# A decoder layer on eight cores: the second feed-forward weight is rounded by POOL, and the queues are laid out anew

## The chip, the cores and the metric

One Trainium2 chip, eight NeuronCores. Each core runs the same program on two of the sixteen sequences; nothing is exchanged between cores. The time is that of the slowest core, in microseconds, measured on the device. TensorE is called PE, VectorE DVE, ScalarE ACT, GpSimd POOL and SyncE SP, as in the profile.

## The reference, cut to what matters

Three blocks, each followed by a residual sum and a layer norm: a guided sum over the trajectory of the last 8 differences, a causal cross-attention of 16 heads against a context, and a feed-forward block with quantised weights and activations. The change touches the weight quantisation of the last block.

```python
def weight_quant(w):
    scale = 1.0 / jnp.clip(jnp.mean(jnp.abs(w)), 1e-05)
    return jnp.clip(jnp.round(w * scale), -1, 1) / scale

h = bit_linear(x, w1)                 # x: (.., 256, 512), w1: (2048, 512)
h = depthwise_conv1d(h, conv_w, conv_b)   # three taps along the sequence
h = silu(h)
y = bit_linear(h, w2)                 # w2: (512, 2048)
x = layernorm(x + y)
```

## The kernel before, in words

A core works on two sequences, 0 and 1, one behind the other but overlapped. In each the rows are 2 tiles of 128; the model width is 4 tiles, the hidden width 16. Every engine has its own queue: a list of calls in the order written by hand in the program, and semaphores between them. Nothing moves past a waiting call on its engine. So the order of the calls is part of the kernel, and the change rewrites much of it on all five queues.

The stages, with the names of the calls:

- Trajectory block: `differences`, `diff_high`, `diff_low`, `traj_dots`, `traj_exp`, `traj_window`, `traj_sum`, `traj_out`, `traj_norm`. Numbers are split into a high and a low fp16 part, the low part by DVE or POOL (`split_low`, `ctx_low`, `att_low`).
- Projections: `proj_k`, `proj_v`, `proj_x1T` (transposes of the block's input), `proj_q`, and `heads_k`, `heads_q` (transposes by heads, evicted by `heads_even` on ACT and `heads_odd` on DVE).
- Attention in 8 units, four for each sequence: `att_scores` (PE), `att_max` and `att_negmax` (DVE), `att_maxT` (PE), `att_rowmax` (ACT), `att_shifted` (PE), `att_exp` (ACT), `att_values` (PE), `att_evict` (ACT), `att_outT` (PE), `att_norm` (DVE), `att_high` (ACT), `att_low` (POOL), then `out_proj` (PE, which needs `att_low` of two units for each of its halves), `mid_sum`, `mid_moments` (DVE), `rstd_mid` (POOL), `mid_norm` (ACT) and `mid_scales` (DVE).
- Feed-forward up: `x_ints`, `x_high` (ACT), `x_low` (DVE), `x_transposed`, then `ffn_up(c, j)` for j in 0..7, each evicted by `up_centre` (ACT, middle tap) and `up_sides` (DVE, the two side taps, four instructions), `silu` by groups of four tiles.
- Feed-forward down: `hid_max` (DVE), `hid_maxT` (PE), `hid_scales` (DVE), `diag_row` (PE), `hid_row` (ACT), `hid_mult` (three groups of sequence 1 and two of sequence 0 on DVE, the rest on POOL), `hid_wide` (ACT), `ffn_down(f, grp)` (PE), `last_sum`, `last_moments` (DVE), `rstd_last` (POOL), `last_norm` (ACT), `store_out` (SP).

The two feed-forward weights come in fp32 in eight pieces of 128x2048 (m = 0 to 3 for the first weight, 4 to 7 for the second, a quarter of it each), into the four buffers `raw`. For each weight:

- `weight_mean(m)` on ACT sums the absolute values; `weight_sum(i)` on DVE and PE adds them up; `weight_scale(i)` on DVE gives the factor in `wsc` and raises `w_v[i]` to `WV_SCALE`.
- `quantise(m)` on ACT multiplies by the factor and rounds to int8 into one of two buffers `q8` (line 540, semaphore `w_q8`).
- `quantise(m)` on DVE clamps to -1 and 1 and writes fp8 into `w1` or `w2` (line 919, semaphore `w_q`).

`ffn_up` with j == 0 waits for `w_q` of 4, and `ffn_down` with grp == 0 for `w_q` of 8:

```python
if grp == 0:
    pe.wait_ge(w_q, 8)
```

`stage(k)` on SP loads a piece when its buffer is free: after `split_low` of the attention weight that was there before, or for the second weight after `w_q8`. The bank `ps_z` is shared in turn by `att_maxT`, `att_outT` and `weight_sum`; its order is in `Z_USES`, so that `att_maxT(5)` waits for `weight_scale(1)`.

Of the kernel before, what the change touches and what calls it, by code (L numbers as in the profile page):

```python
# [32 lines left out]
def decoder_layer(nc, x, xn, ctxT, G, WqT, WkT, WvT, WpT, biases, w1T, cw, cb, w2T,  # L33
# [13 lines left out]
    with ExitStack() as ctx:  # L47
# [147 lines left out]
        w_sum, w_q8, w_q, w_v, w_pe, tap_v = (sem("w_sum"), sem("w_q8"), sem("w_q"), sems("w_v"), sems("w_pe"),  # L195
# [90 lines left out]
        WV_SUM, WV_SCALE = 1, 3  # L286
        Z_SUMS = [0, 3]
# [20 lines left out]
        def _(sp):  # L308
            def stage(k):
# [7 lines left out]
                else:  # L317
                    sp.wait_ge(w_q8, k - 7)
# [48 lines left out]
            load_masks()  # L367
            load_ctx(1)
            load_biases()
            stage(1)  # L370
# [18 lines left out]
        def _(pool):  # L389
# [45 lines left out]

            def att_low(u):
# [51 lines left out]
            unit_half()  # L488
# [4 lines left out]
            weights(0)  # L493
            split_low(1)
            rstd_traj(0)
            weights(1)
# [9 lines left out]
            rstd_mid(0, 1)  # L506
            att_low(4)
            att_low(5)
            att_low(6)
# [4 lines left out]
            hid_mult(0, 3)  # L514
            hid_mult(1, 3)
# [6 lines left out]
        def _(act):  # L522
# [13 lines left out]
            def quantise(m):  # L536

                act.wait_ge(w_v[m // 4], WV_SCALE)
                wait(act, w_q, m - 1)
                act.activation(q8[m % 2], raw[m % RAW], ACT.Identity, scale=wsc[:, 4 + m // 4:5 + m // 4]  # L540
                               ).then_inc(w_q8, 1)
# [63 lines left out]
            def proj_high(kind, b, t):  # L605

                if kind == "x":
                    act.wait_ge(b_pe[b], PART[kind] + t + 1)
                    copy(x1T[b][:, 0, 2 * t:2 * t + 2], ps_t[b][:, t].rearrange("p (t s) -> p t s", t=2)
# [135 lines left out]
            guide_parts()  # L745
            diff_high(0)
# [9 lines left out]
            ctx_high(1)  # L756
            split_high(0)
            bias_high()
            window_high(0)
            own_high(1)  # L760
            traj_exp(1)
            weights_high(1)
            split_high(1)
            split_high(2)
            split_high(3)
            traj_norm(0)
            window_high(1)
            proj_high("k", 0, 0)
            proj_high("k", 0, 1)
            weight_mean(0)  # L770
            proj_high("x", 0, 0)
            proj_high("x", 0, 1)
            heads_even("k", 0, 0)
            weight_mean(1)
            heads_even("k", 0, 1)
            proj_high("k", 1, 0)
            traj_norm(1)
            proj_high("k", 1, 1)
            heads_even("k", 1, 0)
            weight_mean(2)  # L780
            weight_mean(3)
            proj_high("q", 0, 0)
            proj_high("q", 0, 1)
            heads_even("k", 1, 1)
            heads_even("q", 0, 0)
            heads_even("q", 0, 1)
            proj_high("x", 1, 0)
            proj_high("x", 1, 1)
            att_rowmax(0)
            att_exp(0, 0)  # L790
# [9 lines left out]
            quantise(2)  # L800
            att_rowmax(2)
            proj_high("q", 1, 0)
            proj_high("q", 1, 1)
            att_evict(1)
            att_exp(2, 0)
            att_exp(2, 1)
            heads_even("q", 1, 0)
# [3 lines left out]
            att_high(0)  # L811
            heads_even("q", 1, 1)
            att_exp(3, 0)
            att_exp(3, 1)
            att_evict(2)
            att_high(1)
# [88 lines left out]
        def _(dve):  # L905
# [7 lines left out]
            def quantise(m):  # L913
# [3 lines left out]
                if m >= 4:  # L917
                    dst, src = w2[:, 4 * (m - 4):4 * (m - 4) + 4, :], src.rearrange("p (t n) -> p t n", t=4)
# [961 lines left out]
```

## Time and profile before

| | us |
|---|---|
| median of 3 runs | 236.74 (235.94 to 237.32) |
| the profiled execution, its own time | 235.1 |
| its longest span (core 5) | 233.3 |
| spans of the eight cores | 227.6 to 233.3 |
| busy on core 5: PE, DVE, ACT, POOL | 188.0, 154.3, 151.4, 55.6 |

The span runs from the first to the last instruction of a core. Busy shares are means over stages with different limits, and PE's busy time counts matmuls at whatever clock was granted. The profile shows core 5, the slowest one.

### The profile page before, as it was taken

How to read it: one execution, taken by the hardware profiler on the slowest of the kernel's cores; microseconds unless marked ns; L12 is line 12 of the kernel's file. 1: busy time of each engine (PE TensorE's matmuls, PEld its weight loads, DVE VectorE, ACT ScalarE, POOL GpSimd, SP SyncE). 2: the span in 40 equal slices, each digit the busy share in tenths (PEclk: the TensorE clock that was granted, in tenths of full speed). 3: DMA queues.
4: the chain of work that ended last, by engine and by line, in shares of the span. 5: the costliest groups of instructions: out<-in, count | busy, mean ns of one | idle time of the engine just before them, and what ended most of it. 6: DMA issues, size and time to landing. Idle time of an engine off the chain costs nothing.

```text
span 233.3 us, 3873 instructions; the slowest of 8 cores (227.6 to 233.3 us)
## 1 busy us (share of the span) xinstructions
PE 188.0 (81%) x1490; PEld 120.5 (52%) x1490; DVE 154.3 (66%) x300; ACT 151.4 (65%) x215; POOL 55.6 (24%) x85
## 2 busy tenths in 40 slices
PE   0358479999999989999999799999865995197470
PEld 0245344576475755647655487765653894033230
DVE  0666858246513565675567863778799999997952
ACT  3444969573865632798997758887688458570552
POOL 0221585991810000000223000104400003401432
PEclk9999679999999985999999959999997999559996
DMA  5999945315050000059600000000000000000022
GB/s 140 301 261 272 276 162 181 117 63 180 4 174 8 0 0 3 0 195 313 217 0 4 0 3 0 4 0 3 0 0 0 3 1 0 0 3 0 0 90 90
DMA packets 9026, 17.89 MB, mean 77 GB/s; under 512 B 1064, under 2 KB 2600, under 8 KB 8496
## 3 DMA queue, kind: packets, MB, share of 16 engines
q1 hardware_dynamic: 9008, 17.65, 23.8%
q8 instruction: 12, 0.20, 0.3%
q14 instruction: 6, 0.05, 0.1%
HBM read 16.60 MB, written 1.05 MB: 76 GB/s over the span
## 4 chain that ended last, share of the span: by engine, by line
PE 65%; DVE 22%; ACT 5%; DMA 3%; issue 2%; SPq 1%; POOL 0%; DVEq 0%; POOLq 0%
DVE work L1131 7%; PE ps_o L1578 5%; PE ps_y L1436 5%; PE ps_f L1640 5%; PE ps_y L1535 4%; PE ps_f L1659 4%; DMA work<-in_xn 3%; DVE parts L1140 3%; DVE parts L1157 3%; PE ps_f L1608 2%; PE ps_f L1457 2%; PE ps_o L1418 2%; PE ps_x L1608 2%; PE ps_z L1418 2%; PE ps_f L1366 2%; PE ps_x L1366 2%
## 5 line engine op out<-in xcount | busy, mean ns | idle before, releaser
L440 POOL TENSOR_TENSOR parts<-oT,parts 128x256 f16<-128x256 f32 x8 | 6.2, 784 | 83.4 <-ACT parts L524 83.4
L1068 DVE TENSOR_REDUCE nmax<-ps_x 128x2 f32<-128x512 f32 (+1 forms) x24 | 15.9, 685 | 9.9 <-PE ps_x L1511 5.1
L448 POOL TENSOR_TENSOR work<-work,on 128x1024 f32<-128x1024 f32 x3 | 8.1, 2698 | 42.3 <-ACT on L524 42.3
L1131 DVE SCALAR_TENSOR_TENSOR work<-ps_f,taps,work 128x255 f32<-128x255 f32 x32 | 13.7, 476 | 6.6 <-ACT work L698 6.2
L394 POOL TENSOR_TENSOR sm<-sm,halves 128x1 f32<-128x1 f32 (+1 forms) x14 | 10.6, 756 | 31.2 <-DVE sm L946 21.5
L1640 PE MATMUL ps_f<-ctxb,w 128*128 128x256 f16 x128 | 15.2, 273 | 2.9 <-DVE work L1131 2.9
L534 ACT ACTIVATE junk8a<-rawb 128x2048 int8<-128x2048 f32 x8 | 15.2, 1900 | 2.7 <-DMA rawb<-in_w1T 2.7
L1659 PE MATMUL ps_f<-w,work 128*128 128x512 fp8e4 x32 | 10.1, 486 | 7.9 <-ACT work L524 7.9
L540 ACT ACTIVATE q8a<-rawb,wsc 128x2048 int8<-128x2048 f32 x8 | 15.7, 1991 | 0.0
L1640 PEld LDWEIGHTS ps_f<-ctxb,w 128*128 128x128 fp8e4 x128 | 12.1, 98 | 5.4 <-DVE work L1131 3.4
L1140 DVE TENSOR_REDUCE parts<-work 128x256 f32<-128x3072 f32 (+1 forms) x4 | 14.5, 3674 | 0.0
L1436 PE MATMUL ps_y<-parts,wv 128*128 128x256 f16 x96 | 11.9, 273 | 0.0
L524 ACT ACTIVATE work<-parts 128x1024 bf16<-128x1024 int8 x8 | 8.5, 1057 | 4.2 <-DVE parts L1157 3.9
L919 DVE TENSOR_SCALAR w<-q8a 128x2048 fp8e4<-128x2048 int8 x8 | 9.6, 1208 | 1.9 <-ACT q8a L540 1.9
L698 ACT ACTIVATE work<-ps_f,cbc,taps 128x256 f32<-128x256 f32 x16 | 8.1, 558 | 4.2 <-PE ps_f L1640 4.2
L1659 PEld LDWEIGHTS ps_f<-w,work 128*128 128x128 bf16 x32 | 3.7, 120 | 13.5 <-ACT work L524 8.1
L1659 PE MATMUL ps_x<-w,work 128*128 128x512 fp8e4 x32 | 7.3, 380 | 4.2 <-ACT work L524 4.2
L645 ACT ACTIVATE pt<-ps_y 128x512 f32<-128x512 f32 x12 | 7.1, 594 | 5.0 <-PE ps_y L1548 3.3
L1535 PE MATMUL ps_y<-nmr,selc 16*128 16x128 bf16 x96 | 9.8, 224 | 0.4 <-ACT nmr L524 0.4
L645 ACT ACTIVATE qkn<-ps_y 128x512 f32<-128x512 f32 x12 | 7.1, 594 | 4.5 <-PE ps_y L1557 2.8
L705 ACT ACTIVATE work<-work 128x1024 f32<-128x1024 f32 x8 | 8.5, 1056 | 2.5 <-DVE work L1131 2.3
L1640 PE MATMUL ps_x<-ctxb,w 128*128 128x256 f16 x64 | 8.6, 301 | 1.7 <-ACT ctxb L524 1.7
(267 smaller groups left out, 491.4 us busy)
## 6 DMA issues: line engine op xcount, KB each, us to landing
rawb<-in_w1T SPq DMA_DIRECT2D x4, 1024.0 KB, 5.4
rawb<-in_w2T SPq DMA_DIRECT2D x4, 1024.0 KB, 6.5
xin<-in_x SPq DMA_DIRECT2D x2, 512.0 KB, 7.5
work<-in_xn SPq DMA_DIRECT2D x2, 512.0 KB, 8.8
ctxb<-in_ctxT SPq DMA_DIRECT2D x2, 512.0 KB, 9.9
rawb<-in_WkT SPq DMA_DIRECT2D x1, 1024.0 KB, 12.7
rawb<-in_WvT SPq DMA_DIRECT2D x1, 1024.0 KB, 9.4
rawb<-in_WqT SPq DMA_DIRECT2D x1, 1024.0 KB, 12.9
```

Source lines behind the costliest of these rows:

```text
L394: return tt(dst, src, halves[:, e * TT:e * TT + src.shape[1]], ALU.pow)
L534: act.activation(junk8[m % 2], raw[m % RAW], ACT.Abs, accum_out=msum[:, m:m + 1]).then_inc(w_sum, 1)
L540: act.activation(q8[m % 2], raw[m % RAW], ACT.Identity, scale=wsc[:, 4 + m // 4:5 + m // 4]).then_inc(w_q8, 1)
L645: act.activation(pt[u % 2][:, s], ps_y[:, (3 * u + s) % 2], ACT.Exp, scale=HEAD_SCALE).then_inc(d_e, 1)
L1068: dve.tensor_reduce(dst, ps_x[:, (3 * u + s) % 2].rearrange("p (g k) -> p g k", g=heads), AX.X, ALU.max).then_inc(d_mx, 1)
L1131: last = stt(dst, src, taps[:, ht, tap:tap + 1], dst, ALU.mult, ALU.add)
L1140: dve.tensor_reduce(hm[c][:, half], h[c][:, groups].rearrange("p t s -> p s t"), AX.X, ALU.max, apply_absolute_value=True).then_inc(f_mx[c ...
L1436: last = mm(o, wv[:, l, kt, f], cT[b][:, r, kt], start=False, stop=(kt, i) == (DT - 1, 2))
L1535: mm(dst, selc[:, row:row + 1].to_broadcast([16, P]), nmr[:, u % 2], start=start, stop=False, skip_group_check=True)
L1578: last = mm(ps_o[32 * g:32 * g + 32, o + T * P:o + S], w, e, start=T == 0, stop=T == 1)
L1640: last = mm(banks[j % len(banks)][:, i * S:(i + 1) * S], w1[:, kt, ht * P:(ht + 1) * P], xqT[c][:, part, kt], start=(kt, part) == (0, 0), ...
L1659: last = mm(ps_c[f][:, t], hq[f][:, ht, t * P:(t + 1) * P], w2[:, ht], start=ht == 0, stop=ht == HT - 1)
```

## The change

Four pieces of the second weight (m = 4 to 7) leave ACT. POOL multiplies by the factor and takes the minimum with 1, then takes the maximum with -1 and adds the rounding constant 1.5 x 2^23, in place in `raw`, each pass in four instructions of 128x512. DVE subtracts the constant and writes fp8. The first weight stays as it was. A further wait (`v_pe`) is put before the copy of x1's transpose. The calls are in another order on every queue.

```diff
+        MAGIC = 1.5 * 2 ** 23
+        ON_POOL = [4, 5, 6, 7]
...
+        def rounded(m):
+
+            return (w_q, m + 1) if m in ON_POOL else (w_q8, sum(1 for n in range(m + 1) if n not in ON_POOL))
...
+            def round_weights(m):
+
+                n = sum(1 for i in range(m) if i in ON_POOL)
+                pool.wait_ge(w_v[m // 4], WV_SCALE)
+                v = raw[m % RAW].rearrange("p (k c) -> p k c", k=4)
+                for k in range(4):
+                    last = ts(v[:, k], v[:, k], wsc[:, 4 + m // 4:5 + m // 4], 1.0, ALU.mult, ALU.min)
+                last.then_inc(w_rp, 1)
+                pool.wait_ge(w_rp, n + 1)
+                for k in range(4):
+                    last = ts(v[:, k], v[:, k], -1.0, MAGIC, ALU.max, ALU.add)
+                last.then_inc(w_rd, 1)
...
             def quantise(m):
 
-                dve.wait_ge(w_q8, m + 1)
-                dst, src = w1[:, m % 4, :], q8[m % 2]
+                dst = w1[:, m % 4, :] if m < 4 else w2[:, 4 * (m - 4):4 * (m - 4) + 4, :]
+                if m in ON_POOL:
+                    dve.wait_ge(w_rd, sum(1 for i in range(m + 1) if i in ON_POOL))
+                    src = raw[m % RAW]
...
+                if m in ON_POOL:
+                    ts(dst, src, MAGIC, None, ALU.subtract, saturate=False).then_inc(w_q, 1)
+                else:
+                    ts(dst, src, -1.0, 1.0, ALU.max, ALU.min, saturate=False).then_inc(w_q, 1)
```

The order of the calls, where the text speaks of it. SP, the loads:

```diff
             load_x(0)
+            load_taps()
+            load_biases()
             load_x(1)
+            load_window()
+            stage(1)
+            load_masks()
             load_ctx(0)
-            load_taps()
-            load_window()
             stage(0)
...
             stage(2)
             stage(3)
+            load_ctx(1)
             stage(4)
+            stage(6)
             stage(5)
-            stage(6)
             stage(7)
+            stage(9)
             stage(8)
             stage(10)
-            stage(9)
             stage(11)
```

POOL:

```diff
             rstd_mid(0, 0)
             rstd_mid(0, 1)
+            round_weights(4)
+            round_weights(5)
             att_low(4)
             att_low(5)
+            round_weights(6)
             att_low(6)
             att_low(7)
             rstd_mid(1, 0)
             rstd_mid(1, 1)
             hid_mult(0, 2)
             hid_mult(0, 3)
+            round_weights(7)
             hid_mult(1, 3)
```

ACT: `bias_high()` goes ahead of `diff_high(0)`; `quantise(4)` to `quantise(7)` are gone; `weight_mean(3)` stands right before `heads_even("q", 0, 1)` and `att_rowmax(0)`; `mid_norm(0, 1)` right behind `mid_norm(0, 0)`, ahead of `att_exp(4, 1)`; `hid_row(0)` behind `up_centre(1, 3)` instead of `up_centre(1, 7)`.

DVE, the end:

```diff
             up_sides(1, 0)
+            hid_scales(0)
             up_sides(1, 1)
             up_sides(1, 2)
             up_sides(1, 3)
-            hid_scales(0)
             up_sides(1, 4)
+            hid_mult(0, 0)
             up_sides(1, 5)
+            hid_mult(0, 1)
             up_sides(1, 6)
             up_sides(1, 7)
-            hid_mult(0, 0)
-            hid_mult(0, 1)
+            quantise(7)
             hid_max(1, 0)
             hid_max(1, 1)
             hid_scales(1)
+            hid_mult(1, 0)
             last_sum(0, 0)
-            last_sum(0, 1)
-            hid_mult(1, 0)
             hid_mult(1, 1)
             hid_mult(1, 2)
             last_moments(0, 0)
+            last_sum(0, 1)
             last_moments(0, 1)
```

Earlier on DVE `quantise(7)` stood between `mid_moments(1, 0)` and `mid_sum(1, 1)`, `quantise(6)` right behind `quantise(5)`; now `quantise(6)` is behind `up_sides(0, 3)`.

PE:

```diff
-            heads_q(0, 1, 0)
-            heads_q(0, 1, 1)
             proj_x1T(1, 0)
             att_scores(0, 0)
+            att_scores(0, 1)
+            heads_q(0, 1, 0)
+            att_scores(0, 2)
+            heads_q(0, 1, 1)
             proj_x1T(1, 1)
-            att_scores(0, 1)
-            att_scores(0, 2)
...
             ffn_up(0, 3)
             att_outT(7)
+            ffn_up(0, 4)
             out_proj(1, 0)
             out_proj(1, 1)
-            ffn_up(0, 4)
...
             ffn_up(1, 2)
+            hid_maxT(0)
             ffn_up(1, 3)
-            hid_maxT(0)
+            diag_row(0)
             ffn_up(1, 4)
             ffn_up(1, 5)
             ffn_up(1, 6)
             ffn_up(1, 7)
-            diag_row(0)
             ffn_down(0, 0)
             ffn_down(0, 1)
             ffn_down(0, 2)
             hid_maxT(1)
+            diag_row(1)
             ffn_down(0, 3)
-            diag_row(1)
```

## Rows read from the trace of the kernel before

**Rows 1.** The cores: span and mean granted TensorE clock.
```profile
core 3: 232.5 us, clock 0.923
core 5: 233.3 us, clock 0.919
```

**Rows 2.** Busy time by stretch, core 3, then core 5; PEclk is the granted clock.
```profile
core 3: us, PE busy (x) PEld busy (x) DVE busy (x) ACT busy (x) POOL busy (x), PEclk, DMA share, GB/s
82.00:94.00 12.00, 11.36 (x125) 7.28 (x123) 9.41 (x21) 5.46 (x11) 0.00 (x0) 1.00 0.01 1
...
82.00:94.00 12.00, 11.36 (x94) 6.41 (x92) 7.28 (x15) 3.52 (x7) 0.00 (x0) 0.72 0.01 1
130.00:142.00 12.00, 10.53 (x99) 7.55 (x96) 8.71 (x22) 8.69 (x13) 0.00 (x0) 0.72 0.01 1
```

**Rows 3.** Busy time by stretch, core 5, later stretches, same columns.
```profile
180.00:200.00 20.00, 15.47 (x133) 13.45 (x131) 19.61 (x39) 11.31 (x21) 3.50 (x2) 0.93 0.00 1
...
204.00:212.00 8.00, 8.00 (x28) 3.35 (x27) 6.55 (x2) 4.47 (x5) 0.00 (x0) 0.68 0.01 2
```

**Rows 4.** The chain that ended last: start us, us, what.
```profile
165.04 1.76 PE ps_f L1640 x16
...
178.42 7.18 DVE parts L1140 x2
...
203.38 8.18 PE ps_f L1659 x24
```

**Rows 5.** Timeline of POOL: start, us, instruction, [idle before <-releaser].
```profile
127.93 0.19 POOL L418 TENSOR_TENSOR sm<-sm 128x1 f32<-128x1 f32 x1
148.24 1.07 POOL L440 TENSOR_TENSOR parts<-oT,parts 128x256 f16<-128x256 f32 x1 [20.12 <-ACT parts L524]
...
196.50 4.66 POOL L448 TENSOR_TENSOR work<-work,on 128x1024 f32<-128x1024 f32 x2 [28.43 <-ACT on L524]
```

**Rows 6.** The costliest groups: the scaling on ACT, busy us, mean ns, idle before.
```profile
L540 ACT ACTIVATE q8a<-rawb,wsc 128x2048 int8<-128x2048 f32 x8 | 15.7, 1991 | 0.0
```

**Rows 7.** Waits of PE in 77 to 168 us: total, times, longest.
```profile
PE ps_z L1520 <- DVE wsc L930: 1.5, 1, 1.5
```

**Rows 8.** Groups of POOL by shape: busy us, mean ns of one, idle before.
```profile
L476 POOL TENSOR_TENSOR wp<-rawb,wp 128x512 f16<-128x512 f32 x4 | 4.5, 1156 | 0.1
L416 POOL TENSOR_SCALAR sm<-mv 128x1 f32<-128x1 f32 x8 | 1.7, 218 | 0.0
...
L468 POOL CAST identh<-ident 128x128 f16<-128x128 f32 x1 | 0.3, 289 | 0.1
```

**Rows 9.** Groups of DVE by shape: its tensor_scalar on fp32, same columns.
```profile
L1151 DVE TENSOR_SCALAR keys<-ident,sm 128x128 f32<-128x128 f32 x4 | 1.0, 284 | 0.1
...
L1175 DVE TENSOR_SCALAR x<-x,gsm 128x512 f32<-128x512 f32 x1 | 0.5, 487 | 0.0
```

**Rows 10.** Lines 448 and 1157: ns min/median/max, first and last start.
```profile
L448 POOL TENSOR_TENSOR work<-work,on x3: 2340/2359/3394, 196.5 to 215.0; 128x1024 f32<-128x1024 f32 x3
...
L1157 DVE TENSOR_TENSOR parts<-work,on x5: 1209/1215/3373, 200.7 to 219.4; 128x1024 int8<-128x1024 f32 x5
```

**Rows 11.** Timeline of DVE around the second half of the out projection.
```profile
163.80 1.22 DVE L919 TENSOR_SCALAR w<-q8a 128x2048 fp8e4<-128x2048 int8 x1
165.07 0.69 DVE L1096 TENSOR_TENSOR xin<-ps_x,x 128x512 f32<-128x512 f32 x1
...
167.88 1.78 DVE L1131 SCALAR_TENSOR_TENSOR work<-ps_f,taps,work 128x255 f32<-128x255 f32 x4 [0.98 <-ACT work L698]
```

**Rows 12.** Timeline of DVE and POOL near the end.
```profile
192.28 0.68 DVE L1146 TENSOR_REDUCE sm<-ps_f 128x2 f32<-128x512 f32 x1
...
193.92 3.46 DVE L1131 SCALAR_TENSOR_TENSOR work<-ps_x,taps,work 128x255 f32<-128x255 f32 x8
...
213.29 0.48 DVE L1151 TENSOR_SCALAR keys<-ident,sm 128x128 f32<-128x128 f32 x2
...
215.04 3.39 POOL L448 TENSOR_TENSOR work<-work,on 128x1024 f32<-128x1024 f32 x1 [13.88 <-ACT on L524]
```

**Rows 13.** Timeline of PE at the first attention unit.
```profile
84.87 0.39 PE L1535 MATMUL ps_y<-nmr,selc 16*128 16x128 bf16 x4 [0.36 <-ACT nmr L524]
```

More of the change, by code:

```diff
@@ L536, in quantise @@
             def quantise(m):
+                n = sum(1 for i in range(m) if i not in ON_POOL)
                 act.wait_ge(w_v[m // 4], WV_SCALE)
-                wait(act, w_q, m - 1)
-                act.activation(q8[m % 2], raw[m % RAW], ACT.Identity, scale=wsc[:, 4 + m // 4:5 + m // 4]
+                if n > 1:
+                    act.wait_ge(w_q, [i for i in range(m) if i not in ON_POOL][n - 2] + 1)
+                act.activation(q8[n % 2], raw[m % RAW], ACT.Identity, scale=wsc[:, 4 + m // 4:5 + m // 4]
                                ).then_inc(w_q8, 1)
@@ L745, in _ @@
             guide_parts()
+            bias_high()
             diff_high(0)
@@ L799, in _ @@
             quantise(1)
-            quantise(2)
-            att_rowmax(2)
+            att_high(0)
             proj_high("q", 1, 0)
             proj_high("q", 1, 1)
+            att_rowmax(2)
+            quantise(2)
+            att_exp(2, 0)
             att_evict(1)
-            att_exp(2, 0)
+            heads_even("q", 1, 0)
             att_exp(2, 1)
-            heads_even("q", 1, 0)
             att_exp(2, 2)
@@ L820, in _ @@
             att_rowmax(4)
+            att_high(1)
+            att_high(2)
             weight_mean(5)
-            att_high(2)
             att_high(3)
@@ L1250, in _ @@
             proj_low("x", 1, 1)
+            att_norm(0)
+            weight_scale(0)
             att_max(2, 1)
             att_max(2, 2)
+            quantise(0)
             att_negmax(2)
-            att_norm(0)
-            weight_scale(0)
+            quantise(1)
             att_max(3, 0)
-            att_max(3, 1)
-            quantise(0)
-            quantise(1)
-            quantise(2)
             proj_low("q", 1, 0)
             proj_low("q", 1, 1)
-            scaled_taps()
+            att_max(3, 1)
             att_max(3, 2)
             att_negmax(3)
+            heads_odd("q", 1, 0)
             att_norm(1)
-            heads_odd("q", 1, 0)
+            heads_odd("q", 1, 1)
+            quantise(2)
             att_max(4, 0)
@@ L1288, in _ @@
             att_max(6, 2)
+            att_negmax(6)
+            att_norm(4)
             att_max(7, 0)
             x_low(0)
-            att_negmax(6)
-            att_norm(4)
             quantise(3)
@@ L1296, in _ @@
             att_negmax(7)
+            att_norm(5)
             up_sides(0, 0)
-            att_norm(5)
             quantise(4)
+            quantise(5)
             up_sides(0, 1)
@@ L1745, in _ @@
             att_shifted(2, 0)
+            heads_q(1, 0, 0)
+            heads_q(1, 0, 1)
             att_shifted(2, 1)
-            heads_q(1, 0, 0)
             att_shifted(2, 2)
             att_outT(1)
-            heads_q(1, 0, 1)
             heads_q(1, 1, 0)
+            heads_q(1, 1, 1)
+            att_scores(4, 0)
             att_maxT(3)
@@ L1761, in _ @@
             att_values(3)
-            heads_q(1, 1, 1)
             att_maxT(4)
```

188 lines of the change are left out of this document (89 added, 99 removed).

## The prediction

> **What bounds the kernel now.** I read the spans of the cores first [rows 1]: the metric is the slowest core, and the eight lie between 227.6 and 233.3 us. The profiled execution took 235.1 us, 1.8 above its longest span; the median of the runs, 236.74, is 1.6 above it. I forecast a difference on this trace and add it to the median. Next the busy time by stage on core 5: up to about 166 us PE is nearly full (10.53 of 12 us even in its weakest stretch, 130:142 [rows 2]); in 180:200 VectorE is, with 19.6 of 20 us, against 11.3 of ScalarE [rows 3]. The chain that ended last says the same: at 165.04 it is on PE, at 178.42 on VectorE (the maximum of the hidden rows), and at 203.38 PE takes over with 24 matmuls of the down projection, 8.18 us [rows 4]. POOL idles 28.4 us before 196.50 [rows 5].
>
> So three questions: what the freed ScalarE time is worth where PE is the bound, what the last quarter costs where VectorE is, and what the new order does to PE's gaps.
>
> **The scaling on ScalarE.** Four ACTIVATE of 1.99 us go [rows 6], 8.0 us, all between 140 and 163. They lie beside a full PE: PE's one long wait in 77 to 168 is 1.5 us for VectorE's weight scale, not for ScalarE's quantising [rows 7]. I cost the removal at nothing; the cover is PE's own work.
>
> **The same work on POOL.** Eight tensor_scalar of 128x512 fp32 a quarter, 32 in all, and no row has one. Lower end: POOL's CAST of 128 columns takes 289 ns and its tensor_scalar of one column 218, so 0.56 ns a column and 0.50 us for 512. Upper end: the two-input subtraction of 128x512, 1.16 us. I take 0.64, nearer the one-input end as one tensor is read, but not on it, as two operations are done on each column: 5.1 us a quarter (4.0 to 9.3) [rows 8]. Quarters 4 and 5 can start when the scale is ready, about 131.5, the end of that wait of PE, and end near 144, also with some 2 us of blocking; att_low(4), queued behind them, ran at 148.24 [rows 5]. At 1.16 us they would end at 152, and the out projection that needs att_low(4) and (5) ran its last half from 162. Quarter 6 stands before att_low(6) and (7), on which that half waits; from about 151 it ends near 157, at 1.16 us near 162. The cover is PE's work up to there; without it each microsecond more would count.
>
> The Trainium skill (GPSIMD Engine Reference, section Engine selection) says to keep elementwise work on VectorE and calls a one-input operation of GpSimd roughly line-rate. The same page, section Elementwise — side-by-side cycle accounting, has 1.03 cycles a column for simple bodies, at 1.2 GHz an estimated 0.44 us for 512 columns, 3.5 us a quarter without the starts; by that the sum below is the same, as no wait depends on it. No row here shows such an instruction.
>
> **VectorE's part.** Its clamp from int8, 1.21 us, becomes a subtraction from fp32. VectorE's tensor_scalar in SBUF takes 487 ns for 512 fp32 columns and 284 for 128, 0.53 ns a column, so 1.3 us for 2048 [rows 9]. The upper bound is the two-input row, 1.21 us for 1024 columns, so 2.4 us [rows 10]. I take 1.25, no change for quarters 4 to 6, which lie before 160, where VectorE has gaps (8.7 of 12 us busy in 130:142 [rows 2]).
>
> **Quarter 7 is what costs.** Before, quantise(7) ran at 163.80 while VectorE would have waited anyway: the sum that follows it started at 165.07, when the out projection ended at 165.04 [rows 11]. Now round_weights(7) stands on POOL behind hid_mult(0,2) and (0,3), and quantise(7) on VectorE behind up_sides(1,7). ffn_down(0,0) waits for all eight quarters, so PE's last stage starts no earlier than its end. Step by step, with nothing changed upstream:
> - ffn_up(0,4) now precedes the out projection, 1.76 us on PE [rows 4]. mid_sum(1,1) starts at 166.8 instead of 165.07; before, VectorE idled 0.98 us for ScalarE at 167.88 [rows 11], and that gap closes. Then the scales, the side taps and x_low in order: hid_max(0,0) starts at about 179.1 instead of 178.3. +0.8.
> - hid_max(0) 7.2 [rows 4], eight up_sides of 1.73 (3.46 for two), hid_scales 1.64 (192.28 to 193.92) [rows 12], two hid_mult of 1.2 [rows 10]. The two hid_mult now meet POOL's row of eight instructions. What such a meeting does is plain in the trace: VectorE's L1157 takes 1.21 us alone and 3.37 behind a POOL instruction, POOL's L448 2.34 alone and 3.39 behind VectorE [rows 10]. One 0.64 us instruction at a time: about 0.25 us for each, +0.5.
> - quantise(7) itself, on an engine that is the bound there: +1.25. It would start at 203.4 + 0.8 + 0.5 = 204.7.
> - Is POOL ready? hid_scales(0) ends near 189.9; diagonal row, ScalarE's copy and the start of POOL's multiply took 1.27 us in the second half (213.77 to 215.04) [rows 12]; hid_mult(0,2) and (0,3) 4.66 [rows 5]: 195.8. Eight instructions 5.1, plus 2.4 for VectorE's two: 203.3, 1.4 before VectorE asks. No wait at 0.64 us.
> PE then starts near 205.9 instead of 203.38, +2.5. It had been idle for some 8 us and began at the low clock (0.68 granted in 204:212 [rows 3], between 1.2 and 2.4 GHz); it does so again. hid_maxT(1) sits behind 24 of those matmuls, 1.5 us after VectorE was done, so both shift alike, and in the tail the exchanged last_sum and hid_mult fill the wait behind POOL. Nothing is given back there: +2.5.
>
> **The new order on PE.** heads_q(0,1,0), heads_q(0,1,1) and x1T(1,1) move from in front of the first scores into the gaps behind them. There core 5 idles several times for some 0.3 us, as at 84.87 [rows 13]. With the three (0.9 and 0.4 us of transposes, and 0.33 of waiting for a bank) behind them the first scores can start some 1.7 us earlier; the three come back in the gaps, where 0.3 us each are free, and one gap of some 0.5 us is left (ScalarE's weight_mean(3), 2.1 us, stands before heads_even(q,0,1)), so values(0) comes about 1.3 earlier. -1.3. At 130 PE waits 1.5 us for weight_scale(1) [rows 7], which is behind mid_scales(0). Now mid_norm(0,1) comes ahead of two exponentials; it can't start before POOL's rstd_mid(0,1) ends at 128.12 [rows 5], so the exponentials wait and values(4) with them, about 0.95 us of idle in front of maxT(5) and 0.3 behind, with one more scores done: -0.4. The start (the loads, Wk after Wv) I cost at nothing: it is the trajectory's chain that PE follows there, and Wk is first needed after it; the cover is gone if x or the biases land late (D).
>
> **Sum.** +2.5 - 1.3 - 0.4 = +0.8: 235.9 for the profiled execution, 236.74 + 0.8 = **237.5 us**.
>
> **Rivals.**
> *A, as above*: 0.38. Own range 235.8 to 239.0 (quantise(7) at 2.4 us adds 1.15; a longer gap at 83 takes back the 1.3).
> *B, POOL is late with quarter 7*: 0.17. At 1.16 us an instruction POOL ends at 195.8 + 9.3 + 2.4 = 207.5, 2.8 after VectorE asks: 240.3; it decides from (204.7 - 195.8 - 2.4) / 8 = 0.81 us an instruction. For it: scale, minimum and pointer operand are more than a cast. Against it: every one-input row is cheap.
> *C, the gaps of PE close and the clock stays up*: 0.33, faster. Granted clock on core 5 was 0.72 in 82:94 and in 130:142; core 3 had 1.00 in the first stretch and still ended at 232.5 [rows 1, 2]. The first is thus worth at most 0.8 to the slowest core; the second costs 12 x 0.28 = 3.4 us at most and begins after the gap at 130. Half of it with the first: -2.5 against A, 235.0; all of it, 233.3. It decides once the gaps there fall well under 1 us.
> *D, small VectorE operations held in attention, or a late start*: 0.12, slower. While POOL rounds quarters 4 and 5 the pairs of att_negmax, x_low and quantise(3) meet it, 9 operations at some 0.3 us, about half of it before PE: +1.5, 239.0. The same by the biases: bias_high now stands before diff_high(0), at the head of the first chain, and holds it if the small loads land late; I bound that by the same 1.5 us.
> The Trainium skill (SBUF — State Buffer, section Who interferes with whom) has it that whichever of the two starts first holds the shared ports for its whole instruction; by that rule each of D's meetings is a full block, and its time 239.0. The rows of L1157 and L448 agree [rows 10].
>
> **How the numbers follow.** 0.5% is 1.2 us, about what a measurement here can tell from no change. Faster than 235.5: 0.30 of C and 0.03 of A. Within: 0.22 of A, 0.03 of C. Slower: the rest of A, B and D. The range takes C's half and B's most: 233.7 to 240.2.
>
> **What would show it.** POOL's tensor_scalar of 512 columns near 640 ns; quantise(7) ending near 206 less what the front won, with the first L1659 right behind it; VectorE without idle from 168 on; ScalarE idle where it quantised. The first L1503 over a microsecond earlier, and no idle of 1.5 us at L1520. Wrong: the first L1659 behind a POOL wait (B), or already at 203 or earlier with the clock at 1.00 in 130:142 (C).

## The result: 264.35 us against 236.34, and the profile after

The changed kernel took 264.35 us (median of 4 runs) against 236.34 for the kernel before beside it. The ratio is 1.118 (95% interval 1.109 to 1.126). One of the four runs, 282.12, was in the chip's second, slower state, in which the cores of one die show a lower granted clock; it is in the median but not in the ratio. The prediction was 237.5 us with a range to 240.2, so it missed by 27 us, and by 24 from the end of the range. The profiled execution took 263.4 us, with a longest span of 261.6.

Three of the costliest groups of core 3 after (line, engine, operation, tile and shapes, count | busy us, mean ns of one | idle before). They answer to [rows 8] and [rows 6]:

```profile
L448 POOL TENSOR_SCALAR rawb<-rawb,wsc 128x512 f32<-128x512 f32 x16 | 33.6, 2118 | 3.3 <-DVE wsc L961 3.3
L452 POOL TENSOR_SCALAR rawb<-rawb 128x512 f32<-128x512 f32 x16 | 30.4, 1921 | 0.3
L948 DVE TENSOR_SCALAR w<-rawb 128x2048 fp8e4<-128x2048 f32 x4 | 6.3, 1575 | 31.1 <-POOL rawb L452 31.1
```

An instruction of `round_weights` takes 2.12 or 1.92 us, where the sum had 0.64 and its range ended at 1.16. A quarter is 16 us of POOL and not 5.1; POOL's busy time went from 55.6 to 121.4 us. The third row gives the other side: VectorE idled 31.1 us in front of its four subtractions.

The timeline of POOL on core 3 after, which answers to [rows 5] (start, us, instruction, count, [idle before <-releaser]):

```profile
127.02 9.02 POOL L448 TENSOR_SCALAR rawb<-rawb,wsc 128x512 f32<-128x512 f32 x4 [3.34 <-DVE wsc L961]
136.13 7.59 POOL L452 TENSOR_SCALAR rawb<-rawb 128x512 f32<-128x512 f32 x4
143.71 8.13 POOL L448 TENSOR_SCALAR rawb<-rawb,wsc 128x512 f32<-128x512 f32 x4
151.93 7.59 POOL L452 TENSOR_SCALAR rawb<-rawb 128x512 f32<-128x512 f32 x4
159.49 2.28 POOL L459 TENSOR_TENSOR parts<-oT,parts 128x256 f16<-128x256 f32 x2
161.75 7.92 POOL L448 TENSOR_SCALAR rawb<-rawb,wsc 128x512 f32<-128x512 f32 x4
169.75 7.58 POOL L452 TENSOR_SCALAR rawb<-rawb 128x512 f32<-128x512 f32 x4
177.30 2.27 POOL L459 TENSOR_TENSOR parts<-oT,parts 128x256 f16<-128x256 f32 x2
...
209.81 4.69 POOL L467 TENSOR_TENSOR work<-work,on 128x1024 f32<-128x1024 f32 x2 [21.30 <-ACT on L547]
214.46 8.56 POOL L448 TENSOR_SCALAR rawb<-rawb,wsc 128x512 f32<-128x512 f32 x4
223.11 7.59 POOL L452 TENSOR_SCALAR rawb<-rawb 128x512 f32<-128x512 f32 x4
```

From 127 to 179 POOL doesn't idle. att_low(4), at 148.24 before on core 5, runs at 159.49 behind quarters 4 and 5; att_low(6) and (7) run at 177.30 behind quarter 6; quarter 7 ends at 230.7. The timeline of PE shows where it waited for each of the three (same columns):

```profile
162.98 3.60 PE L1671 MATMUL ps_f<-ctxb,w 128*128 128x256 f16 x16 [13.43 <-DVE work L1162]
179.63 0.60 PE L1636 MATMUL ps_x<-bpart,bsel 8*128 8x512 f16 x1 [6.68 <-POOL parts L459]
...
232.10 7.68 PE L1690 MATMUL ps_f<-w,work 128*128 128x512 fp8e4 x24 [15.87 <-DVE w L948]
```

The first wait names VectorE's side taps. The timeline of VectorE tells why they were late: they stand behind quantise(5), and that stood 14.09 us for POOL.

```profile
159.55 1.68 DVE L948 TENSOR_SCALAR w<-rawb 128x2048 fp8e4<-128x2048 f32 x1 [14.09 <-POOL rawb L452]
...
177.37 1.68 DVE L948 TENSOR_SCALAR w<-rawb 128x2048 fp8e4<-128x2048 f32 x1 [6.87 <-POOL rawb L452]
...
230.73 1.23 DVE L948 TENSOR_SCALAR w<-rawb 128x2048 fp8e4<-128x2048 f32 x1 [8.16 <-POOL rawb L452]
```

13.4 and 6.7 are new, and of the 15.9 some 8 were there before: 28.1 us in all, against a measured difference of 28.0. That the two agree so closely is in part chance: the front's gain (next) and the loss by the lower clock behind the gaps are both inside that balance, with opposite signs. In 150:160 PE did nothing on core 3, and the granted clock was 0.58. The chain that ended last, POOL 0% before, now has POOL at 29%, from which it comes to VectorE and to PE's last stage ([rows 4]):

```profile
223.11 7.60 POOL rawb L452 x4
230.73 1.24 DVE w L948
232.10 7.68 PE ps_f L1690 x24
```

The front went better than I had it. Busy time by stretch of core 5, which answers to the second and third row of [rows 2]:

```profile
82.00:94.00 12.00, 12.00 (x123) 7.41 (x121) 7.81 (x19) 8.49 (x14) 0.00 (x0) 1.00 0.01 1
130.00:142.00 12.00, 11.60 (x136) 8.63 (x134) 8.46 (x17) 7.38 (x15) 11.91 (x7) 1.00 0.01 2
```

PE has no gap left in 82:94, and the granted clock is 1.00 in both stretches on all eight cores. Before, it was 0.72 in 82:94 on cores 0, 1 and 5 and 1.00 on the other five, and 0.72 to 0.78 in 130:142 on all eight. The last instruction of weight_scale(1) started at 126.1 instead of 131.2 on core 5, at 126.7 instead of 129.0 on core 3. The clock is rival C, in the front; it was there and was paid back several times over.

### The profile page after: what moved, and what is told of

Read it like the earlier page. It is cut to its first block, busy times and chain, and to the rows that moved or that the text cites. A ratio compares the mean times of both kernels' runs of the same rounds, so it can differ in the third digit from the quotient of the medians.

```text
span 261.6 us, 3901 instructions; the slowest of 8 cores (258.8 to 261.6 us)
## 1 busy us (share of the span) xinstructions
PE 187.3 (72%) x1490; PEld 119.5 (46%) x1490; DVE 154.2 (59%) x300; ACT 143.0 (55%) x211; POOL 121.4 (46%) x117
## 4 chain that ended last, share of the span: by engine, by line
PE 48%; POOL 29%; DVE 11%; ACT 5%; DMA 3%; issue 2%; SPq 1%; DVEq 0%; POOLq 0%; ACTq 0%
POOL rawb L448 13%; POOL rawb L452 12%; PE ps_y L1467 4%; DMA work<-in_xn 3%; PE ps_f L1690 3%; PE ps_f L1639 2%; PE ps_o L1449 2%; PE ps_z L1449 2%; PE ps_f L1488 2%; PE ps_x L1671 2%; PE ps_x L1397 2%; PE ps_f L1397 2%; PE ps_x L1639 2%; POOL parts L459 2%; POOL work L467 2%
## 5 line engine op out<-in xcount | busy, mean ns | idle before, releaser
L448 POOL TENSOR_SCALAR rawb<-rawb,wsc 128x512 f32<-128x512 f32 x16 | 33.6, 2118 | 3.3 <-DVE wsc L961 3.3
L452 POOL TENSOR_SCALAR rawb<-rawb 128x512 f32<-128x512 f32 x16 | 30.4, 1921 | 0.3
L1671 PE MATMUL ps_f<-ctxb,w 128*128 128x256 f16 x128 | 17.6, 299 | 17.3 <-DVE work L1162 17.3
L400 POOL TENSOR_TENSOR sm<-sm,halves 128x1 f32<-128x1 f32 (+1 forms) x14 | 9.7, 695 | 42.1 <-DVE sm L977 31.1
L459 POOL TENSOR_TENSOR parts<-oT,parts 128x256 f16<-128x256 f32 x8 | 7.9, 1005 | 41.8 <-ACT parts L547 41.8
L948 DVE TENSOR_SCALAR w<-rawb 128x2048 fp8e4<-128x2048 f32 x4 | 6.3, 1575 | 31.1 <-POOL rawb L452 31.1
L467 POOL TENSOR_TENSOR work<-work,on 128x1024 f32<-128x1024 f32 x3 | 8.1, 2707 | 33.9 <-ACT on L547 33.9
L1671 PEld LDWEIGHTS ps_f<-ctxb,w 128*128 128x128 fp8e4 x128 | 13.5, 109 | 21.1 <-DVE work L1162 17.9
L1690 PE MATMUL ps_f<-w,work 128*128 128x512 fp8e4 x32 | 9.6, 466 | 15.9 <-DVE w L948 15.9
L575 ACT ACTIVATE xin<-xin,sm 128x512 f32<-128x512 f32 x8 | 6.5, 810 | 18.4 <-POOL sm L424 18.4
L1467 PEld LDWEIGHTS ps_y<-parts,wv 128*128 128x128 f16 x96 | 8.7, 98 | 1.9
```

The source lines that it names most:

```text
L448: last = ts(v[:, k], v[:, k], wsc[:, 4 + m // 4:5 + m // 4], 1.0, ALU.mult, ALU.min)
L452: last = ts(v[:, k], v[:, k], -1.0, MAGIC, ALU.max, ALU.add)
L459: tt(unit_columns(osp[b], 1, q), oT[:, u % 2], unit_columns(osp[b], 0, q), ALU.subtract).then_inc(d_ol, 1)
L467: tt(v, v, sc2[f][:, None, :].to_broadcast([P, HG, S]), ALU.mult).then_inc(f_hm[f], 1)
L1467: last = mm(o, wv[:, l, kt, f], cT[b][:, r, kt], start=False, stop=(kt, i) == (DT - 1, 2))
L1671: last = mm(banks[j % len(banks)][:, i * S:(i + 1) * S], w1[:, kt, ht * P:(ht + 1) * P], xqT[c][:, part, kt], start=(kt, part) == (0, 0), ...
```

## The experiments

Each row is the median, that of the kernel before measured beside it, and the ratio of the two with its 95% interval.

| kernel | us | before | ratio |
|---|---|---|---|
| changed kernel | 264.35 | 236.34 | 1.118 (1.109 to 1.126) |
| e1 order only | 233.91 | 235.35 | 0.995 (0.992 to 0.998) |
| e1 once more | 234.09 | 235.40 | 0.998 (0.995 to 1.000) |
| e2 old order, POOL rounds | 277.28 | 235.35 | 1.183 (1.175 to 1.191) |
| e4 quarter 7 on ScalarE | 255.37 | 235.35 | 1.089 (1.083 to 1.095) |
| e7 only quarter 7 on POOL | 243.03 | 236.50 | 1.027 (1.022 to 1.032) |
| e8 only quarter 4 on POOL | 234.12 | 236.50 | 0.989 (0.983 to 0.994) |
| e5 order only, quantise(7) early | 233.82 | 236.50 | 0.989 (0.983 to 0.995) |
| e10 multiply-then-add form | 230.46 | 235.40 | 0.980 (0.975 to 0.985) |
| e11 the same, quarter 7 early | 229.71 | 235.40 | 0.975 (0.971 to 0.979) |
| e13 new order, only quarter 5 in that form | 231.91 | 235.34 | 0.987 (0.983 to 0.991) |
| e12 old order, that form | 245.67 | 235.34 | 1.044 (1.038 to 1.049) |
| e14 old order, that form, all early | 235.44 | 235.16 | 1.002 (0.998 to 1.006) |

**Is it the order or POOL?** e1 has the new order and ScalarE back at its four calls.

```
-        ON_POOL = [4, 5, 6, 7]
+        ON_POOL = []
...      (the calls, shortened)
-            round_weights(4) ... round_weights(7)      (POOL)
+            quantise(4) ... quantise(7)                (ScalarE)
```

> The changed kernel's whole new order, with quarters 4 to 7 scaled by ScalarE and clamped by VectorE as before; POOL rounds nothing. Theory P (POOL's instructions of 1.9 to 2.1 us, not 0.64, are the loss, at three waits): the loss is gone, and what is left is the front's gain (weight_scale(1) ended 2.3 to 5 us earlier in the changed kernel than before, by core) less some 2 us for quantise(7) in its new place behind up_sides(1,7): 232 to 236 us. Theory O (the new order itself costs): above 240, with waits of several us still in front of the out projection or the down projection. Theory G (the front's gain came with the rounding, as it changes when VectorE and POOL meet): no gain in front, 238 to 239.

233.91 us: the loss is gone, theory P. Theory G falls too, as the front's gain is there without the rounding: weight_scale(1) at 126.06 on core 3, against 129.0 before. With the rounding on POOL the new order costs 30.4 us more. The next three kernels put back a part of it each. e8 puts back quarter 4 alone, e7 quarter 7 alone, e4 quarters 4, 5 and 6 (`ON_POOL = [4]`, `[7]`, `[4, 5, 6]`, the other quarters on ScalarE).

> The changed kernel with only quarter 4 rounded by POOL, in POOL's idle stretch ahead of att_low(4); the others scaled by ScalarE. Theory P: 127 + 16.6 = 143.7 us, before ScalarE's part for att_low(4) is there (near 148), so even at the full price the quarter is covered: 233 to 235 us, no change to the order-only kernel. Theory X (POOL at work slows VectorE and with it PE): 1 us or more above the order-only kernel's 233.9.

> The changed kernel with only quarter 7 rounded by POOL; 4, 5 and 6 scaled by ScalarE. Theory P with the measured price (7.9 to 8.6 + 7.6 us for a quarter, not 5.1): POOL is done with hid_mult(0,3) near 195, with the quarter near 211, the subtraction takes 1.3 to 1.7 us, and the down projection starts near 213 instead of 202.2 in the order-only kernel: 243 to 245 us. Theory 'the waits add up through a lower clock or through other work held back': further from it than 1.5 us, on either side.

> The changed kernel with quarter 7 alone back on ScalarE (behind att_high(7)) and clamped by VectorE at the changed kernel's place. Theory P, by places: the last wait (PE idle 15.9 us ahead of the down projection, of which about 8 were there before) goes and the two in attention stay. Down projection at 203.4 + 20.5 (shift of the out projection) + 2 = 226 instead of 232.1: 258 us. If the down projection's late start comes from the attention's delay alone, quarter 7 changes nothing: 263 to 264. If the last wait is most of it: under 252.

Quarter 4: +0.2 us on 233.91. POOL on core 3 of e8:

```profile
125.52 9.02 POOL L448 TENSOR_SCALAR rawb<-rawb,wsc 128x512 f32<-128x512 f32 x4 [3.34 <-DVE wsc L961]
134.63 7.60 POOL L452 TENSOR_SCALAR rawb<-rawb 128x512 f32<-128x512 f32 x4
144.25 1.27 POOL L459 TENSOR_TENSOR parts<-oT,parts 128x256 f16<-128x256 f32 x1 [2.03 <-ACT parts L544]
```

The full 16.7 us lie in POOL's idle time; att_low(4) waits for ScalarE, as before, and not for POOL. Quarter 7 alone: +9.1; POOL's two groups start at 192.11 and 200.75, VectorE stands at quantise(7) from about 200.2 and idles 8.17 us, and PE's last wait is 15.88 us. Quarters 4 to 6: +21.5. That makes 30.6 for 7 and 4 to 6 together, against 30.4 for all four: the parts add up, and no further term is needed. For e4 I had expected 258 us. From the second sum of the out projection to the first down matmul I had put before's 38.3 us (core 5) plus 2; it took 38.3 on core 3.

**Why is the instruction dear?** A first list, e3_prices, gave no result: it needed a scratch tensor, for which SBUF had no room. e3 (e3_price_list) adds a list of POOL instructions behind POOL's last one, on a slot of raw weights that nothing reads any more, each waiting for the one ahead of it:

```
+                for _ in range(2):
+                    pc.link(ts(a, a, 2.0, None, ALU.mult))
+                ...      (and so on, two of each form)
```

> The kernel before with a list of POOL instructions behind POOL's last one, on a slot of the raw weights that is no longer read, where VectorE has nothing left of size to do: two each of a 128x512 fp32 two-input subtraction, a one-operation multiply, a one-operation minimum, multiply then minimum with the factor from a column (in place, and into another quarter of the slot), maximum then add, multiply then add, a copy; then multiply then add at 128 and at 2048 columns. The time of the kernel itself rises by the list's length and says nothing. Theory P1 (the second operation is what is dear): one operation 0.9 to 1.1 us, two 1.9 to 2.1. Theory P2 (minimum, maximum or the factor from a column is dear): multiply then add near 1 us, only the forms with those near 2. Theory P3 (any fp32 tensor_scalar is dear on POOL): all near 2. Theory X (contention with VectorE made it dear in the changed kernel): all under 1.2 us here.

POOL's groups by shape on core 2 (count | busy us, mean ns of one | idle before):

```profile
L495 POOL TENSOR_TENSOR rawb<-rawb 128x512 f32<-128x512 f32 x2 | 2.5, 1261 | 0.2
L497 POOL TENSOR_SCALAR rawb<-rawb 128x512 f32<-128x512 f32 x2 | 3.0, 1502 | 0.2
L499 POOL TENSOR_SCALAR rawb<-rawb 128x512 f32<-128x512 f32 x2 | 3.0, 1486 | 0.2
L501 POOL TENSOR_SCALAR rawb<-rawb,onesf 128x512 f32<-128x512 f32 x2 | 4.0, 1997 | 0.2
L503 POOL TENSOR_SCALAR rawb<-rawb 128x512 f32<-128x512 f32 x2 | 3.9, 1932 | 0.2
L505 POOL TENSOR_SCALAR rawb<-rawb 128x512 f32<-128x512 f32 x2 | 1.2, 617 | 0.2
L509 POOL COPY rawb<-rawb 128x512 f32<-128x512 f32 x2 | 1.2, 609 | 0.1
L511 POOL TENSOR_SCALAR rawb<-rawb 128x128 f32<-128x128 f32 x2 | 0.6, 298 | 0.2
L512 POOL TENSOR_SCALAR rawb<-rawb 128x2048 f32<-128x2048 f32 x1 | 1.9, 1897 | 0.1
```

In order: subtraction of two tensors 1.26 us each, a multiply alone 1.50, a minimum alone 1.49, multiply then minimum with a column's factor 2.00, maximum then add 1.93; and then multiply then add: 0.62, nearly as the copy, 0.61. The last two rows are multiply then add over 128 and 2048 columns. Theory X falls: where VectorE has nothing of size to do, the two forms of `round_weights` cost what they cost in the kernel, where the medians are 2.00 and 1.92. A meeting of the engines isn't the cause; it lengthened single instructions of the first form, up to 3.06, and its mean to 2.12. None of the other three theories holds whole either, as a multiply alone is dearer than a multiply with an add. e9 is a second list:

> A second list of POOL instructions of 128x512 fp32 behind the kernel before, two each: multiply then add with constants (0.62 us in the first list); multiply then add with the factor from a column; multiply then minimum with constants; multiply then minimum with the factor from a column; maximum then minimum; add then multiply; add alone; multiply then subtract; multiply then multiply; multiply then add into int8; and multiply then add over 2048 columns with the factor from a column. Theory 'one pair is fast, multiply then add, and every other goes by the general way': only those with that pair take 0.6 to 0.7 us, all others 1.5 to 2.0. Theory 'minimum and maximum are dear, and a missing second operation': add then multiply, multiply then subtract, multiply then multiply are fast too. Theory 'the factor from a column costs': multiply then add with it takes 1 us or more.

The timeline of POOL on core 3, two a row; between the two lies a pause of 0.09 us or less, which is taken off below:

```profile
230.19 1.48 POOL L497 TENSOR_SCALAR rawb<-rawb,onesf 128x512 f32<-128x512 f32 x2
231.76 3.96 POOL L499 TENSOR_SCALAR rawb<-rawb 128x512 f32<-128x512 f32 x2
...
239.98 3.94 POOL L503 TENSOR_SCALAR rawb<-rawb 128x512 f32<-128x512 f32 x2
244.01 1.32 POOL L505 TENSOR_SCALAR rawb<-rawb 128x512 f32<-128x512 f32 x2
245.41 3.08 POOL L507 TENSOR_SCALAR rawb<-rawb 128x512 f32<-128x512 f32 x2
248.57 3.94 POOL L509 TENSOR_SCALAR rawb<-rawb 128x512 f32<-128x512 f32 x2
252.59 1.32 POOL L511 TENSOR_SCALAR rawb<-rawb 128x512 f32<-128x512 f32 x2
254.01 1.48 POOL L513 TENSOR_SCALAR rawb<-rawb,onesf 128x512 int8<-128x512 f32 x2
```

Multiply then add with a column's factor 0.69, into int8 the same (first and last row); multiply then minimum with constants 1.93; maximum then minimum 1.93; add then multiply 0.62; add alone 1.50; multiply then subtract 1.93; multiply then multiply 0.62. So pairs made of adds and multiplies took 0.62, or 0.69 with a factor from a column; a single operation took 1.5, and a pair with a minimum, maximum or subtraction 1.93 to 2.00. The factor from a column costs 0.07. Why the pairs differ, no run shows.

**The same change in the cheap form.** e10 keeps every call where the changed kernel has it (shortened; the wait between the two passes goes with them):

```
-    ts(v[:, k], v[:, k], wsc[...], 1.0, ALU.mult, ALU.min)   x4
-    ts(v[:, k], v[:, k], -1.0, MAGIC, ALU.max, ALU.add)      x4
+    ts(v[:, k], v[:, k], wsc[...], MAGIC, ALU.mult, ALU.add) x4
-    src = raw[m % RAW]                                       (VectorE)
+    src = raw[m % RAW].bitcast(I8).rearrange("p (n f) -> p n f", f=4)[:, :, 0]
-    ts(dst, src, MAGIC, None, ALU.subtract, ...)
+    ts(dst, src, -1.0, 1.0, ALU.max, ALU.min, ...)
```

The sum with the constant (`bitcast` reads the same bytes as int8, and index 0 of each four is the lowest) holds the rounded value in its lowest byte, which VectorE clamps as it did ScalarE's int8 (for scaled weights within -128 to 127). e11 also moves round_weights(7) behind round_weights(6) and quantise(7) behind mid_moments(1,0); e5 moves quantise(7) alone, in the order-only kernel.

> The changed kernel with one thing else: POOL's eight instructions a quarter (multiply then minimum, maximum then add) become four of multiply then add (factor from a column, the rounding constant added), and VectorE clamps the lowest byte of each word, as an int8, to -1..1. The same work on the same engine at the same places; only the form differs. Theory P1' (the pair of operations sets POOL's price; multiply then add took 0.62 us in the price list): a quarter takes 2.5 us instead of 16.5, all three waits go, POOL is ready with quarter 7 near 195: as the order-only kernel, 233 to 235 us. Rival F (a factor from a column is dear too, near 2 us each, 8 us a quarter): two waits of some 3 us less than before, 243 to 250 us. Rival M (POOL's work as such hurts, by meeting VectorE): over 237.

> The multiply-then-add kernel with quarter 7 early: round_weights(7) behind round_weights(6), ahead of att_low(6), and quantise(7) on VectorE behind mid_moments(1,0). All rounding is then done ahead of the hidden rows, and nothing of it lies where VectorE is the bound: 1.2 us under the multiply-then-add kernel by my sum, 232.8 us. Rival (seen at the order-only kernel, where the same move of quantise(7) gave 0.1 us): no difference of over 0.5 us between the two.

> The new order without the rounding on POOL (as in the order-only kernel), with one call moved: VectorE's quantise(7) stands behind mid_moments(1,0), where it stood before the change, instead of behind up_sides(1,7). VectorE waits for the out projection there, 1.19 us in the order-only kernel, so the 1.2 us of the clamp go into a gap, and the down projection starts 1.2 us earlier: 0.9 to 1.3 us under the order-only kernel, 232.7 us. Rival: the clamp there delays the projection's second sum and with it the scales of batch 1, and nothing is won: 233.9.

> The order-only kernel once more, beside the multiply-then-add kernels, for the comparison under 1%: ScalarE scales all quarters, VectorE clamps. If freeing ScalarE of four ACTIVATE of 2 us is worth nothing, as I predicted, it stands within 0.5 us of the multiply-then-add kernel; if it is worth something, it is 1 us or more slower.

e10 took 230.46 us, 33.9 less than the changed kernel with the same rounding at the same places, and 2% less than the kernel before (0.975 to 0.985). POOL's mean there is 753 ns an instruction, and a quarter has four of them instead of eight; VectorE's clamp takes 1.22 us, as its subtraction did, 1.23. The price of the form, pairs and passes together, is thus the whole loss, and more: e10 is also 3.6 us under the order-only kernel beside it, which I had not expected. e11 is the fastest kernel of this study, 229.71 us, 0.75 under e10 where I had 1.2, which the two intervals don't tell apart; e5 stands 0.1 under e1, though its ratio is 0.6% lower, which leaves its size open.

Why the early quarter gives so little is in the timeline of PE of e11:

```profile
192.51 5.87 PE L1683 MATMUL ps_f<-w,work 128*128 128x512 fp8e4 x24 [2.17 <-ACT work L543]
203.86 1.12 PE L1673 MATMUL ps_x<-ident,parts 128*128 128x128 f32 x4 [5.47 <-DVE parts L1164]
```

In e10 those 24 matmuls start at 198.93. Here they start 6.4 us earlier, and then PE waits 5.47 us for VectorE's maximum of the second half. PE's start there isn't what sets the end; VectorE's row of work is.

**Where do the 3.6 us come from?** Between order-only and e10 ScalarE loses its four ACTIVATE and POOL gets 16 instructions; VectorE's clamp is the same length in both. As POOL can only lose by it, the gain is to be looked for on ScalarE. ScalarE of the order-only kernel (e1 once more), core 3, then PE of it:

```profile
140.74 2.02 ACT L561 ACTIVATE q8a<-rawb,wsc 128x2048 int8<-128x2048 f32 x1
142.63 0.25 ACT L543 ACTIVATE nmr<-ps_z 16x128 bf16<-16x128 bf16 x1
```

```profile
142.93 0.39 PE L1566 MATMUL ps_y<-nmr,selc 16*128 16x128 bf16 x4 [1.33 <-ACT nmr L543]
```

A copy of 0.25 us stands behind one of 2 us, and PE waits for the small one. In e10 the copy ran at 140.27 and PE had no gap. Then the clock: busy time in 142:150 of core 3, order-only and e10.

```profile
142.00:150.00 8.00, 7.02 (x70) 4.42 (x71) 3.76 (x6) 6.93 (x12) 1.88 (x2) 0.79 0.01 2
```

```profile
142.00:150.00 8.00, 8.00 (x113) 5.77 (x112) 5.45 (x12) 4.91 (x10) 3.34 (x5) 1.00 0.01 2
```

70 matmuls against 113; the last 0.9 us of the gap are in the first row, what else they differ by is the clock and which matmuls fall in it. The granted clock there was between 0.57 and 0.79 on the eight cores of the order-only kernel and 1.00 on all eight of e10. On core 3 the out projection's first half starts at 156.78 in the one and at 153.35 in the other, 3.4 us. e13 takes away this one ACTIVATE only (`ON_POOL = [5]` in e10); e12 and e14 ask whether the four cost anything in the old order.

> The new order with quarter 5 alone on POOL in the cheap form; quarters 4, 6 and 7 scaled by ScalarE. In the order-only kernel the ACTIVATE of quarter 5 (140.74, 1.99 us) stood ahead of the copy nmr (142.63), PE waited 1.33 us for that at 142.93, and the granted clock in 142:150 was 0.79 instead of 1.00. Theory S1 (this one ACTIVATE is nearly all that the order-only kernel lacks against the multiply-then-add kernel, 234.1 against 230.5): 230.5 to 231.5 us. Rival S2 (each of the four costs its share): 233 us or more.

231.91 us, between the two expectations, and the clock in 142:150 was 1.00 on all cores: this one carries 2.2 of the 3.6 us. The traces agree: from weight_scale(1) to the out projection's first sum it took 33.2 to 34.8 us in the order-only kernel, by core, 30.7 here and 30.0 in e10, on every core. So 0.7 of the other 1.4 lies in that stretch too; the rest isn't traced.

> The order of the kernel before, with the rounding on POOL put at the changed kernel's places (quarters 4 and 5 ahead of att_low(4), 6 ahead of att_low(6), 7 behind hid_mult(0,3)) and quantise(7) on VectorE behind up_sides(1,7). Theory P: the three waits come back whole, and start later, as the front's gain is missing: 264.35 plus 2 to 5, so 266 to 269 us, POOL's instructions again 1.9 to 2.1 us. Theory O: well under 255, as the old order hides part of it.

> The order of the kernel before with the rounding on POOL in the cheap form (multiply then add, VectorE clamps the low byte), at the places of the old-order run: quarters 4 and 5 ahead of att_low(4), 6 ahead of att_low(6), 7 behind hid_mult(0,3), quantise(7) behind up_sides(1,7). Theory S (in the old order ScalarE's four ACTIVATE lie beside a full PE, as I read it, and are worth nothing there; they cost PE only in the new order, where the copy nmr stands behind one): nothing won, and 1.2 to 2 us lost for the late quantise(7): 236 to 238 us, 0 to 1% over the kernel before. Rival S' (they cost the old order too, and I misread the trace): 2 us or more under the kernel before, 231 to 234.

> As the old-order multiply-then-add kernel, but with all four quarters rounded by POOL ahead of att_low(4) and quantise(7) on VectorE behind mid_moments(1,0), its old place. Before, quarter 6 stood on POOL behind att_low(5), and VectorE's quantise(6), which in the old order stands ahead of att_norm(7), idled 3.70 us for it. Now ScalarE's four ACTIVATE are the one thing that is gone. Theory S (in the old order they lie beside a full PE and cost nothing): 234.8 to 236.0 us, within 0.5% of before. Rival S' (they cost something there too, as in the new order): 231 to 234 us.

e2 took 277.28 and e12 245.67 us, some 8 us over the upper ends of what I had expected, and for a reason of my layout at least in part. The old order has VectorE's quantise(6) ahead of att_norm(7), and I had put quarter 6 on POOL behind att_low(5). VectorE of e12, core 3:

```profile
159.73 1.68 DVE L942 TENSOR_SCALAR w<-rawb 128x2048 fp8e4<-128x2048 int8 x1 [3.70 <-POOL rawb L448]
```

In e12 the out projection's last half ended 5.2 us later than before (170.26 on core 1 against 165.04 on core 5, the slowest of each), and the down projection started at 213.24 on that core, 9.9 us later. On core 3 PE waited 2.98 us for att_low in front of the second half, and VectorE another 3.36 us for POOL's quarter 7 in front of quantise(7), where it is the bound. In e2 the wait of 3.70 was 15.49 us. So e2 and e12 don't tell what the four ACTIVATE are worth. e14 has all four quarters ahead of att_low(4) and quantise(7) at its old place: 235.44 us against 235.16, 1.002 (0.998 to 1.006). From weight_scale(1) to the first sum it took 30.8 us there as in the kernel before, on seven cores. In the old order the four ACTIVATE are worth nothing that these runs can tell, as the sum had it. The eighth core shows what the clock is worth. Busy time in 130:142 of e14, core 3, then core 7:

```profile
130.00:142.00 12.00, 12.00 (x113) 9.14 (x112) 8.28 (x14) 6.44 (x12) 10.56 (x14) 0.72 0.00 1
130.00:142.00 12.00, 11.80 (x139) 9.17 (x136) 10.20 (x21) 7.42 (x14) 11.78 (x15) 1.00 0.01 1
```

Core 7, the only one with a granted clock of 1.00, took 28.0 us for the same work, 2.8 less. The gap ahead doesn't tell the two apart: on both cores PE waited 1.47 us for weight_scale(1).

| | ScalarE scales | POOL, cheap form |
|---|---|---|
| old order | 235.2 (before) | 235.4 (e14, all four quarters early) |
| new order | 234.1 (e1 once more) | 230.5 (e10), 229.7 (e11, quarter 7 early) |

## Why the prediction was wrong, step by step

- **"I take 0.64" an instruction, bounds 0.50 to 1.16: this is the step that failed.** Measured 1.92 and 2.12, three times the value and 1.7 to 1.8 times the upper end. The reasoning "nearer the one-input end as one tensor is read" took the number of inputs for what sets the price. The runs show that it is which operations are paired: 0.64 would have been right for multiply then add (0.62). The two-input subtraction was no upper bound, since a one-input minimum of the same size took 1.49 us against 1.26 for that subtraction in the same list. The Trainium skill (GPSIMD Engine Reference, section Elementwise — side-by-side cycle accounting) has 1.03 cycles a column for bodies of up to two operations, at 1.2 GHz an estimated 0.86 ns. For multiply then add the runs agree within 4%, (1.90 - 0.62) / 1536 = 0.83 ns a column; the two pairs of this change took 2 us for 512 columns, and there the measurement decides.
- **Rival B** named the mechanism and its point of decision, 0.81 us an instruction. It was priced only up to 1.16 and only at quarter 7. At 2 us all three places where something waits behind a quarter fire; the two in attention are 21.5 of the 30.6 us.
- **"Cost the removal at nothing"** was right for the old order (e14) and wrong for the new one: 3.6 us there, 2.2 of them by the ACTIVATE of quarter 5. I had read the cover from the trace of before and then changed the order that made it.
- **"Hid_max(0,0) +0.8"** was +1.76 for ffn_up(0,4) ahead of the sum and -0.98 for a gap behind it. From the out projection's second sum to hid_max(0,0) it took 12.4 us in the order-only kernel (163.83 to 176.21) against 13.3 before (165.07 to 178.33): -0.9, so the gap closed. The +1.76 lies ahead of the sum, with the -0.4 that is taken up below. From weight_scale(1) to the first sum, at a granted clock of 1.00, it took 28.0 us in the old order (core 7 of e14) and 30.0 in the new (e10): +2.0 against 1.4 in the sum.
- **"+0.5 and +1.25"** for the rest of quarter 7's path: hid_max(0,0) to the down projection took 26.0 or 27.0 us, by core, in the order-only kernel, 25.1 or 26.7 before: +0.9 or +0.3. The +0.5, for meeting POOL's rounding, can't show there, as POOL rounds nothing.
- **VectorE's subtraction, 1.25**: 1.23 alone, 1.68 right behind a POOL instruction. Right for quarter 7.
- **The new order in front, -1.3 and -0.4**: the -1.3 was right. From traj_sum to the first scores it took 45.3 us instead of 46.7 on every core (core 3: 34.51 to 79.83, before 35.43 to 82.14), 1.4 less, and nothing was given back behind them: 12.3 us to weight_scale(0) against 12.4 where the clock was 1.00 before too. What the sum didn't have is the clock (C's mechanism): that stretch took 15.5 us on core 5 before, at 0.72 in 82:94. C's bound of 3.4 us for 130:142 holds too: core 7 of e14 gained 2.8. Most of it was lost again at 142.9 in the order-only kernel.
- **D** (small operations held): e8, with quarter 4 beside attention on POOL, is within 0.2 us of order-only. Not seen in the time, though one of POOL's multiplies there took 3.07 us instead of 1.99.

## What to carry to other kernels

An operation that no row shows has no upper bound from a row of another kind: price it on the chip before it is put in front of a queue, and try its neighbours in form too, as here one pair of operations took a third of the time of another for the same data. Work moved to an idle engine is free only up to the next instruction queued behind it, so ask for each call behind it when it was due. That a step "lies beside a full engine" holds for one order alone; in a new one a 2 us instruction may stand ahead of a 0.25 us copy that the full engine waits for, and the gap then costs its own length and some microseconds at the lower clock.

## What the runs showed of the hardware that was not expected

- POOL's tensor_scalar of 128x512 fp32: 0.62 us for multiply/add pairs, 0.69 with the factor from a column (and into int8), 1.5 for any single operation tried, 1.93 to 2.00 for the pairs with minimum, maximum or subtraction. A second operation, an add, makes a multiply cheaper: 1.50 to 0.62.
- A column's factor over 2048 columns in one instruction took 1.97 us, four of 512 columns in a row 2.69 (e10).
- In the order-only kernel a gap of 1.33 us on PE stood ahead of a stretch with a granted clock of 0.79 on core 3, and 70 matmuls were done in 8 us, where e10 did 113.
- The same queue on two cores of one execution (e14): 28.0 us at a granted clock of 1.00 in 130:142, 30.8 at 0.72, behind the same gap of 1.47 us on PE.
